# GELUs of two tiles in one round, and the token shift by DMA, in a windowed-attention pipeline

## What was changed

- The GELU and the first half of the up product of an even tile n and of tile n + 1 both run in round n + 6 (one tile a round, five behind, before). This holds for the first 12 tiles; the last 4 keep one a round.
- The second half of the up product, the gating, the down product, the second residual and the final norm of these tiles run seven rounds behind (five or six before). The second up product stands behind v, early in the round, and goes to bank 0; the first goes to bank 5 or 6 by the tile's parity.
- VectorE's gating stands ahead of the row statistics, and the first residual ahead of the mask.
- The five or six small products of TensorE that shifted the rows are gone. Three DMAs a tile write the shifted rows to SBUF tiles (three in turn), and VectorE takes statistics and norm from there.
- In odd rounds ScalarE copies the attention output ahead of the middle exponentials.
- Steps of the later blocks that are hung into these rounds move by some places; one load of later weights comes a round later.

```diff
+        PAIRED = N - 4
+        AHEAD = {"up0": lambda n: 6 - n % 2 if n < PAIRED else 5, "gelu": lambda n: 6 - n % 2 if n < PAIRED else 5}
+        for step in ("up1", "gated", "down", "second", "y_spread", "y"):
+            AHEAD[step] = lambda n: 7 if n < PAIRED else 6
+        def due(r, step, behind):
+            n = r - behind
+            return 0 <= n < N and (step not in AHEAD or AHEAD[step](n) == behind)
+        def opened(step, r):
+            return sum(1 for n in range(N) if n + AHEAD[step](n) < r)
-        PE_STEPS = (("shift", 5), ("x", 0), ("v", 1), ("kT", 2), ("q", 0), ("p0", 4), ("k", 0), ("p1", 4), ("down", 6),
-                    ("scores", 2), ("n", 5), ("values", 4), ("qT", 1), ("up0", 5), ("out", 4), ("up1", 5))
+        PE_STEPS = (("x", 0), ("v", 1), ("up1", 7), ("up1", 6), ("kT", 2), ("q", 0), ("p0", 4), ("k", 0), ("p1", 4), ("down", 7),
+                    ("down", 6), ("scores", 2), ("values", 4), ("n", 5), ("qT", 1), ("up0", 6), ("out", 4), ("up0", 5))
         ACT_STEPS = (("x", 0), ("v", 1), ("kT", 2), ("q", 0), ("exp0", 3), ("k", 0), ("exp1", 3), ("out", 4),
-                     ("exp2", 3), ("qT", 1), ("gelu", 5))
+                     ("exp2", 3), ("qT", 1), ("gelu", 6), ("gelu", 5))
+        ACT_ODD = (("x", 0), ("v", 1), ("kT", 2), ("q", 0), ("exp0", 3), ("k", 0), ("out", 4), ("exp1", 3),
+                   ("exp2", 3), ("qT", 1), ("gelu", 6), ("gelu", 5))
-        DVE_STEPS = (("spread", 5), ("kk", 1), ("n", 5), ("p0", 4), ("clip", 1), ("qq", 0), ("second", 6), ("p1", 4),
-                     ("y_spread", 6), ("q", 0), ("nT", 5), ("k", 0), ("masked", 2), ("sums", 3), ("first", 4),
-                     ("maxima", 2), ("gated", 5), ("y", 6))
-        POOL_STEPS = (("power", 5), ("k", 1), ("keep", 4), ("norms", 1), ("kn", 1), ("y", 6), ("p0", 3), ("q", 0),
+        DVE_STEPS = (("kk", 1), ("gated", 7), ("gated", 6), ("p0", 4), ("spread", 5), ("clip", 1), ("qq", 0), ("second", 7),
+                     ("second", 6), ("p1", 4), ("n", 5), ("y_spread", 7), ("y_spread", 6), ("q", 0), ("nT", 5), ("k", 0),
+                     ("first", 4), ("masked", 2), ("sums", 3), ("maxima", 2), ("y", 7), ("y", 6))
+        POOL_STEPS = (("k", 1), ("power", 5), ("keep", 4), ("norms", 1), ("kn", 1), ("y", 7), ("y", 6), ("p0", 3), ("q", 0),
                       ("p1", 3), ("top", 2))
...
-            def shift_rows(n):
-                ...
-                if j:
-                    mm(bank[0][:, half:D], moved[:, 1, :], x[:, t - 1, half:], start=True, stop=False)
-                pe.wait_ge(b_res, n + 1)
-                done = mm(bank[0][:, half:D], moved[:, 0, :], x[:, t, half:], start=not j, stop=True)
-                done = mm(bank[0][:, 0:half], ident[:, :], x[:, t, 0:half], start=True, stop=True)
-                done.then_inc(b_sh, 1)
...
             def up_proj(n, half):
                 pe.wait_ge(f_nT, n + 1)
-                pe.wait_ge(b_pTd[half], last(n + 2))
+                if half:
+                    pe.wait_ge(b_masked, last(n + 5))
+                    pe.wait_ge(f_u, n)
+                    out = bank[0]
+                else:
+                    pe.wait_ge(b_pTd[n % 2], last(n + AHEAD["up0"](n) - 3))
+                    out = bank[5 + n % 2]
...
             def turn_p(n, hp):
                 pe.wait_ge(b_div[hp], n + 1)
-                pe.wait_ge((f_gelu, f_u)[hp], max(n - 1, 0))
+                pe.wait_ge(f_gelu, opened("gelu", n + 4))
...
             def row_statistics(n):
-                dv.wait_ge(b_sh, n + 1)
-                spread(bank[0][:, 0:D], stat[n % 4], f_eps)
+                dv.wait_ge(ld_h[n % RH], h_in[n])
+                if n:
+                    dv.wait_ge(ld_edge[(n - 1) % RH], 16 * ((n - 1) // RH + 1))
+                ...
+                spread(hS[n % RH][:, :], stat[n % 4], f_eps)
...
             def normal_rows(n):
-                normal(nn[n % 2][:, :], bank[0][:, 0:D], stat[n % 4]).then_inc(f_n, 1)
+                normal(nn[n % 2][:, :], hS[n % RH][:, :], stat[n % 4]).then_inc(f_n, 1)
...
+                n = r - 4
+                if 0 <= n < N:
+                    sp.wait_ge(b_res, n + 1)
+                    sp.wait_ge(f_n, max(n - RH + 2, 0))
+                    sync.dma_start(hS[i][:, 0:half], x[:, t, 0:half]).then_inc(ld_h[i], 16)
+                    sync.dma_start(hS[i][1:P, half:], x[0:P - 1, t, half:]).then_inc(ld_h[i], 16)
+                    if n < N - 1:
+                        sync.dma_start(hS[i1][0:1, half:], x[P - 1:P, t, half:] if j < TPB - 1 else zrow[:, :]).then_inc(
+                            ld_edge[n % RH], 16)
...
-                elif r in (first + 5, first + 6):
+                elif r in (first + 6, first + 7):
```

More of the change, by code:

```diff
@@ L110, in program @@
         ident = sb("ident", [P, P])
-        moved = sb("moved", [P, 2, P])
         identb = sb("identb", [P, P], BF16)
@@ L642, in sync_a @@
             sync.dma_start(lower[:, :, :], T["c_lower"]).then_inc(ld_const, 16)
-            sync.dma_start(moved[:, :, :], T["c_moved"]).then_inc(ld_const, 16)
             for g in range(1, NP):
@@ L673, in program @@
         t2 = [rb(f"b_t2{i}", [P, INNER]) for i in range(2)]
-        RS, RV, RR = 4, 5, 3
+        RS, RV, RR, RH = 4, 5, 3, 3
         ss = [rb(f"b_ss{i}", [P, 2 * H1]) for i in range(RS)]
@@ L687, in program @@
         last_rows = ooT[1]
+        hS = [rb(f"f_h{i}", [P, D]) for i in range(RH)]
+        zrow = rb("f_zero", [1, D // 2])
         nn = [rb(f"f_n{i}", [P, D]) for i in range(2)]
@@ L715, in program @@
+        POOL_STEPS = (("k", 1), ("power", 5), ("keep", 4), ("norms", 1), ("kn", 1), ("y", 7), ("y", 6), ("p0", 3), ("q", 0),
                       ("p1", 3), ("top", 2))
-        va_in, va_sum = [], [0] * RV
+        va_in, va_sum, h_in, h_sum = [], [0] * RV, [], [0] * RH
         for n in range(N):
@@ L721, in program @@
             va_in.append(va_sum[n % RV])
+            h_sum[n % RH] += 16 * 2
+            h_in.append(h_sum[n % RH])
         b_xT, b_h, b_q, b_k, b_v = sem("b_xT"), sem("b_h"), sem("b_q"), sem("b_k"), sem("b_v")
@@ L734, in program @@
         ld_va = [sem(f"ld_va{i}") for i in range(RV)]
-        b_sh = sem("b_sh")
+        ld_h = [sem(f"ld_h{i}") for i in range(RH)]
+        ld_edge = [sem(f"ld_edge{i}") for i in range(RH)]
         f_eps, f_rstd = sem("f_eps"), sem("f_rstd")
@@ L819, in scores @@
                 pe.wait_ge(b_masked, n)
-                pe.wait_ge(f_n, max(n - 2, 0))
+                pe.wait_ge(f_u, max(n - 4, 0))
                 pe.wait_ge(a_dve, A_OVER + 1)
@@ L866, in turn_n @@
                 pe.wait_ge(f_n, n + 1)
-                pe.wait_ge(f_res, n)
+                pe.wait_ge(f_res, opened("second", n + 6))
                 tr(bank[7][:, NN], nn[n % 2][:, :], ident[:, :]).then_inc(f_nTT, 1)
@@ L873, in up_proj @@
                 pe.wait_ge(f_nT, n + 1)
-                pe.wait_ge(b_pTd[half], last(n + 2))
+                if half:
[5 more added lines that the diff above has]
+                    out = bank[5 + n % 2]
                 for c in range(3):
                     lo, w = (HID, 0)[half] + c * HCH, HIDC[c]
-                    done = mm(bank[5 + half][0:w, c * P:(c + 1) * P], w1[l][:, lo:lo + w], nT[n % 2][:, :],
-                              start=True, stop=True)
+                    done = mm(out[0:w, c * P:(c + 1) * P], w1[l][:, lo:lo + w], nT[n % 2][:, :], start=True, stop=True)
                 done.then_inc((f_g, f_a)[half], 1)
@@ L884, in down_proj @@
                 pe.wait_ge(f_u, n + 1)
-                pe.wait_ge(b_h, last(n + 7))
+                pe.wait_ge(b_h, last(n + AHEAD["down"](n) + 1))
+                pe.wait_ge(f_res, n)
                 for c in range(3):
@@ L902, in last_half @@
                     done.then_inc(a_later, 1)
-            STEP = {"shift": shift_rows, "x": turn_x, "q": project_q, "k": project_k, "v": project_v, "qT": turn_q, "kT": turn_k,
+            STEP = {"x": turn_x, "q": project_q, "k": project_k, "v": project_v, "qT": turn_q, "kT": turn_k,
                     "scores": scores, "p0": lambda n: turn_p(n, 0), "p1": lambda n: turn_p(n, 1), "values": values,
@@ L912, in tensor_b @@
                 for step, behind in PE_STEPS:
-                    if 0 <= r - behind < N:
+                    if due(r, step, behind):
                         STEP[step](r - behind)
@@ L926, in gelu @@
                 ac.wait_ge(f_g, n + 1)
+                ac.wait_ge(f_u, max(n - 1, 0))
                 for c in range(3):
                     w = HIDC[c]
-                    done = act.activation(gl[n % 2][0:w, c, :], bank[5][0:w, c * P:(c + 1) * P], ACTF.Gelu,
+                    done = act.activation(gl[n % 2][0:w, c, :], bank[5 + n % 2][0:w, c * P:(c + 1) * P], ACTF.Gelu,
                                           bias=b1[l][0:w, 3 + c:4 + c], scale=1.0)
@@ L993, in scalar_b @@
             for r in range(ROUNDS):
-                for step, behind in ACT_STEPS:
-                    if 0 <= r - behind < N:
```

(42 more changed lines are left out.)

## What the kernel has to compute

```python
def shift_token(t):
    t1, t2 = jnp.split(t, 2, axis=-1)
    t2 = jnp.pad(t2, ((0, 0), (1, 0), (0, 0)))[:, :-1]
    return jnp.concatenate([t1, t2], axis=-1)

def _layer(x, wqkv, qs, ksc, wo, lg, lb, w1, b1, w2, b2):
    h = shift_token(x)
    qkv = h @ wqkv
    ...
    o = local_attention(q, k, v)        # window 64, 8 heads of 64
    x = x + o @ wo
    h = shift_token(x)
    mu = h.mean(-1, keepdims=True)
    var = h.var(-1, keepdims=True)
    h = (h - mu) / jnp.sqrt(var + 1e-05) * lg + lb
    h = h @ w1 + b1
    a, g = jnp.split(h, 2, axis=-1)
    h = a * jax.nn.gelu(g, approximate=False)
    x = x + h @ w2 + b2
    return x
```

## The kernel as it stood

| | |
|---|---|
| time, median of 3 runs | 491.69 us (488.92 to 513.75) |
| the profiled execution's own time | 489.32 us |
| its span on the slowest core (core 2) | 487.5 us |
| TensorE busy in the span | 444.0 us (91%) |
| VectorE busy | 383.8 us (79%) |
| ScalarE busy | 365.0 us (75%) |
| GpSimd busy | 198.3 us (41%) |

### One profiled run, no edit

How to read it: one execution, slowest core, us unless ns; L and a number is a source line. 1 busy time by engine, 2 the same in 40 slices (tenths; PEclk the granted TensorE clock), 3 DMA queues, 4 the chain that set the end, 5 groups by cost and what they waited for, 6 DMA issues and landing times.

```text
span 487.5 us, 10827 instructions; the slowest of 8 cores (482.9 to 487.5 us)
## 1 busy us (share of the span) xinstructions
PE 444.0 (91%) x4064; PEld 278.1 (57%) x4064; DVE 383.8 (79%) x752; ACT 365.0 (75%) x825; POOL 198.3 (41%) x240
## 2 busy tenths in 40 slices
PE   5899999999999999988667999999998987879995
PEld 2364344444444353443346777777777876668995
DVE  6869898988888979518978989999999976776342
ACT  4448888888888878755666999999999996446451
POOL 8400000002111111217888888888888843220000
PEclk9969999999999999999999999999999999988999
DMA  6133335232000000002110100414451000000000
GB/s 153 27 51 49 46 46 143 90 108 118 2 2 0 1 1 2 2 6 55 26 24 23 24 23 13 129 38 126 123 146 41 14 1 1 1 1 0 3 7 5
DMA packets 19028, 20.39 MB, mean 42 GB/s; under 512 B 5204, under 2 KB 14208, under 8 KB 18592
## 3 DMA queue, kind: packets, MB, share of 16 engines
q1 hardware_dynamic: 18544, 19.51, 16.1%
q10 hardware_dynamic: 432, 0.20, 0.2%
HBM read 12.88 MB, written 0.13 MB: 27 GB/s over the span
## 4 chain that ended last, share of the span: by engine, by line
PE 48%; POOL 27%; issue 10%; DVE 9%; ACT 3%; DMA 1%; POOLq 0%; SPq 0%; DVEq 0%
PE psum L323 14%; PE psum L293 13%; POOL b_ss L1203 8%; POOL b_r L1191 7%; POOL b_p L1183 5%; DVE a_mx L517 5%; POOL b_r L1218 3%; PE psum L306 3%; PE psum L1525 2%; POOL stat L1178 2%; PE psum L392 2%; PE psum L1536 1%; PE psum L373 1%; PE psum L376 1%; PE psum L1490 1%
## 5 line engine op out<-in xcount | busy, mean ns | idle before, releaser
L517 DVE TENSOR_REDUCE a_mx<-psum 128x1 f32<-128x1024 f32 x128 | 155.5, 1224 | 25.7 <-PE psum L323 25.7
L424 ACT ACTIVATE a_p<-psum 128x512 f32<-128x512 f32 x256 | 139.1, 597 | 31.6 <-PE psum L306 19.0
L323 PE MATMUL psum<-a_k,a_q 64*128 64x512 f32 x256 | 94.6, 457 | 2.9 <-DVE a_mx L517 2.9
L306 PE MATMUL psum<-a_shifted,a_k 64*128 64x512 f32 x256 | 93.7, 446 | 0.2 <-ACT a_shifted L452 0.2
L293 PE MATMUL psum<-a_p,a_v 128*18 128x256 f32 x1024 | 79.8, 385 | 0.2 <-ACT a_oT L461 0.2
L323 PEld LDWEIGHTS psum<-a_k,a_q 64*128 64x128 f32 x256 | 39.4, 189 | 57.0 <-DVE a_mx L517 38.9
L570 POOL CAST a_nmax<-a_mx 128x8 fp32r<-128x8 f32 x16 | 3.2, 198 | 155.3 <-DVE a_mx L517 155.3
L945 ACT ACTIVATE b_p<-b_p,b_mx,b_ss 128x128 f32<-128x128 f32 x128 | 61.7, 484 | 3.4 <-POOL b_mx L1211 3.2
L1203 POOL TENSOR_TENSOR b_ss<-b_ss,minus_half 128x16 f32<-128x16 f32 x16 | 46.7, 2917 | 1.8 <-DVE b_ss L1036 1.1
L1191 POOL TENSOR_TENSOR b_r<-b_t 128x512 f32<-128x512 f32 x32 | 40.7, 1272 | 5.4 <-DVE b_t L1021 5.4
L1183 POOL TENSOR_TENSOR b_p<-b_p,b_rd 128x512 f32<-128x512 f32 x32 | 33.2, 1040 | 22.8 <-DVE b_rd L1089 22.8
(11 more groups left out here) (220 smaller groups left out, 931.6 us busy)
## 6 DMA issues: line engine op xcount, KB each, us to landing
b_va<-b_v SPq DMA_DIRECT2D x30, 128.0 KB, 2.3
b_rot<-in_c_rot SPq DMA_DIRECT2D x2, 1024.0 KB, 9.3
b_kT<-in_fc_w SPq DMA_DIRECT2D x8, 256.0 KB, 3.5
b_wqkv<-in_wqkv SPq DMA_DIRECT2D x2, 768.0 KB
b_rot<-in_c_rope SPq DMA_DIRECT2D x1, 1024.0 KB, 5.7
a_k<-a_hi SPq DMA_DIRECT2D x28, 32.0 KB
a_q<-a_hi SPq DMA_DIRECT2D x28, 32.0 KB
b_wqkv<-in_proj_w SPq DMA_DIRECT2D x3, 256.0 KB, 4.3
```

The source lines that it names most:

```text
L306: mm(out, krows[g][rows, kt * P:(kt + 1) * P], shifted[u % 2][rows, :], start=True, stop=True).then_inc(a_soon, 1)
L323: done = mm(out[i], qrows[g][rows, q0:q0 + P], krows[g][rows, i * BANK:(i + 1) * BANK], start=True, stop=True)
L424: act.activation(probs[t % PROBS][:, :], out, ACTF.Exp, scale=1.0 / float(DH0) ** 0.5).then_inc(a_act, 1)
L517: vec.reduce_max(mx[u % 2][:, qt, hh:hh + 1], psum[:, 2 * (k % 2):2 * (k % 2) + 2, :].rearrange("p a k -> p (a k)"), AXX).then_inc(a_dve, 1)
```

## Forecast, written ahead of the run

The prediction took ScalarE and TensorE, each about 10.9 us of an 11.09 us round in the local layers, as the shared bound. Gaining 0.7 us in each of twelve rounds, 8 us, gave 491.7 - 8 = 483.5 us, range 475 to 491.5.

## Measured

Change in run time: +3.9%.

The changed kernel took 509.76 us (median of 4 runs), the kernel before 491.65 us beside it: slower, ratio 1.0391 with a 95% interval of 1.0356 to 1.0425. One run of each kernel lay in a slower state of the chip (528.57 and 513.75 us) and is left out of the ratio. The profiled execution spans 506.0 us against 487.5, on core 2 in both kernels; rows are of that core where no other is named.

The account below looks back on a forecast made before the run.

Parts of the forecast that it names:

- The last sum of the prediction: Whole kernel: 491.7 us less the 8 us gained in the local layers, written as 483.5 us.
- the fill, the last four tiles and the stages around them stay as they are: Outside the twelve paired rounds of the local layers: no change in time was forecast.
- the 10.4 us a round, the 8 us of gain: Local layers: rounds fall from 11.09 to about 10.4 us, 0.7 us in each of twelve, 8 us in all.
- TensorE, forecast near 10.2: Local layers: without the shift, 0.7 us a round, TensorE's work falls from about 10.9 to 10.1 to 10.2 us.
- VectorE, forecast to keep its 9.9: Local layers: VectorE's wait for the GELU goes, but its 9.9 us of work a round stay.
- the next bound: Local layers, once ScalarE is relieved: TensorE near 10.2 us, VectorE near 9.9, and in-order queues that wait for each other.
- the spared loads: ScalarE, local layers: six pairs each spare two table loads of 1.28 us, 15.4 us in all, 1.28 us a round.
- ScalarE's work of 9.6 to 9.8 us a round: Local layers: ScalarE falls from about 10.9 us a round to this by 1.28 us of table loads.
- the gating waits no longer for the GELU: VectorE, local layers: the 0.92 us wait goes, as the tile is held to the next round.
- the shift by DMA is off the path: Local layers: the moved rows come by DMA a round ahead of their use; no size given.
- The way to 503 us: Local layers: late transfers and second residual stall VectorE about a microsecond in twelve rounds; slower by over 2% given 0.07.

## Looking back

### Why the prediction was wrong

The forecast was 483.5 us, 8 us faster; the kernel took 509.76, 18.1 us slower. (The last sum of the prediction, 491.7 - 8, gives 483.7; the slip is of no weight.)

The main cause is the drain, the rounds in which the last tiles leave the pipeline. From the first residual of tile 13 to the second residual of tile 15 the kernel before took 32.30 us and the changed one 48.14: 15.84 of the 18.5 us between the two profiled executions. The prediction's step that failed is its sentence that the fill, the last four tiles and the stages around them stay as they are; it put them at nothing without a reason. Three things were shown in the drain:

- The hand-over from pairs to single tiles puts the back halves (second up product, gating, down product, second residual) of two tiles, 11 and 12, into one round, the one from tile 13's first residual to tile 14's. They go through one PSUM bank and one slot of the down product, ahead of tile 14's own copies in VectorE's queue. With the steps of the next blocks moved behind the last tile, that round took 17.39 us with pairs and 11.71 us without, and the kernel 523.94 and 519.38 us. On core 0, where TensorE's mean granted clock in that round lay higher (0.88 and 1.00, against 0.60 and 0.77), it took 14.52 and 9.83 us.
- Steps of the next blocks were hung at new places, because the tiles' last norm comes a round later, and hold up the tiles. With all of them behind the last tile in both kernels the difference between after and before is 12.65 us instead of 18.1 (523.94 against 511.29), and the round from tile 14 to 15 falls from 13.00 to 9.07 us. With every tile single and those steps at their new places, the round from tile 13 to 14 took 14.97 us, against 11.71 with them behind the last tile: TensorE waited 3.25 us for ScalarE's copy of a transposed tile of the next block.
- The second up product and the gating of the last tiles stand a round later, and the gating ahead of the next tile's statistics. With the last three tiles' second up product and gating back in the round of the first up product, the stretch from tile 15's first residual to its second fell from 18.86 to 13.83 us and the kernel to 505.82. With the next blocks' steps out of the way the same stretch fell as well, to 12.84 us.

These overlap and are not to be added up. Taken away one after the other, with the clock's part in them, they tell this on the profiled core, from the first residual of tile 13 to the second of tile 15: of the 15.84 us, 8.4 were left with the next blocks' steps behind the last tile in both kernels (39.30 against 30.86), and 2.8 when the pairs were gone from the changed one too (33.65).

TensorE's clock takes part. It was granted at 0.50, the 1.2 GHz level, from 430 to 440 us, against 0.81 in the kernel before, after a stretch in which TensorE had stood still more (busy for 2.54 of 4 us, against 3.44). Half an up product (six records of TensorE), 0.82 to 0.91 us in neighbouring rounds, then takes 1.32 to 1.49. On core 5 the clock was full throughout the drain in both kernels, and the drain took 43.22 us against 32.28: 10.94 us are lost with no fall of the clock, and the 4.9 us more on the slowest core go with it.

The second step that failed is the 10.4 us a round, the 8 us of gain. The steady rounds took 11.01 and 11.55 us in turn, 11.28 on average, against 11.09. ScalarE was relieved as predicted, from 10.88 to 9.70 us of work a round. TensorE, forecast near 10.2, came to 10.46, and VectorE, forecast to keep its 9.9, rose from 10.04 to 10.49, most of it by one small instruction, the clip of the square sums, which took 0.31 us on average before and 0.75 after. The prediction took the next bound from such busy times and missed a ring of dependences as long as the round, across engines that work through their queues in order: VectorE's reciprocal, four instructions of GpSimd (two divisions, two additions), clip, sum of squares, second copy of the probabilities, TensorE's values, ScalarE's copy, out product, first residual, mask, reciprocal, 11.01 us. The new order on VectorE put the row statistics between the two copies of the probabilities, and the clip behind them met GpSimd's second addition. Moving only the clip behind the second copy took it back to 0.16 us, the pair of rounds from 22.56 to 21.73 us and the kernel to 506.0. Without pairs, both table loads back in every round, the rounds were 11.00 to 11.09 us: the spared loads were worth nothing in this order. Even with the clip moved a round took 10.87 us on average, not 10.4; what sets it then was not sought.

What was right: the spared loads, 1.28 us each, and ScalarE's work of 9.6 to 9.8 us a round; the gating waits no longer for the GELU, whose 0.92 us are gone; the shift by DMA is off the path, with one wait of 0.2 us from 260 to 380 us and none from 400 to 460. The way to 503 us that the prediction named, late transfers and a late second residual that cost a microsecond in each of twelve rounds, did not happen; that the time came near it, by another way, is chance.

For a change of table set the Trainium skill, "ScalarE: Activation LUTs", section "What ACT_TABLE_LOAD costs", states about 1283 ns for the load and some 1380 ns more for a drain. The trace agrees with the load (1.28 us) and shows no drain around it: the GELU starts 0.02 us after its load's end (303.34 + 1.28 and 304.64), and the load for the exponentials 0.02 us after the end of ScalarE's instruction ahead of it (307.90 + 0.60 and 308.52), so here the measurement decides.

Left open: round 5, in which the pipeline fills (from tile 0's first residual to tile 1's), grew by 2.76 us (11.08 to 13.84). In it VectorE's norm of the block before waits 2.31 us for GpSimd and lasts 1.29 us, against 1.57 and 0.35 us in the kernel before; this is read from the traces and not tested. Putting the first residual back behind the mask gave 504.95 us, and most of that gain was not in the steady rounds where it was looked for.

### What to carry to other kernels

When one engine of a pipeline is relieved, look for the ring of dependences that closes in one round, across in-order queues, and add up its pieces; here busy shares near 93% on TensorE and VectorE did not name it. A schedule that lets one set of tiles run later than the rest has to catch up somewhere; here that fell into the drain, where nothing else covered it and two tiles queued for single buffers. When the tiles' last steps move, whatever is hung into the drain has to be placed again, on every engine.

### What the runs showed of the hardware that was not expected

A small instruction of VectorE can last as long as the instruction of GpSimd beside it: the clip, a maximum with a constant on 128x16, took 164 ns on average where it stood clear of GpSimd's addition of 128x512, and 590 or 910 ns when it met it, ending within 0.1 us of the addition's end. This is booked as busy, not as waiting. The final norm of a tile (128x128, SBUF to SBUF) did the same in the drain: 1.19 us at 407.22 while GpSimd divided until 408.34 (406.30 + 2.04), against 0.34 us elsewhere.

The Trainium skill, "SBUF — State Buffer", section "Who interferes with whom", says that a `tensor_scalar`, which the clip and the norm are, can run in a mode of VectorE that takes a port pair shared with GpSimd, and that the one which comes second is then blocked until the other's whole instruction is done. The trace agrees for the division and the addition: the ends above lie together. For GpSimd's power of 128x16 it does not, and there the measurement decides; the timeline of the kernel after, GpSimd and VectorE:

```profile
310.82 2.92 POOL L1225 TENSOR_TENSOR b_ss<-b_ss,minus_half 128x16 f32<-128x16 f32 x1
...
311.46 0.33 DVE L1060 TENSOR_SCALAR f_n<-f_h,stat 128x128 f32<-128x128 f32 x1
```

VectorE's norm of 128x128 (the one ahead of the up product, SBUF to SBUF like the final norm) ran its 0.33 us inside GpSimd's 2.92 us, and so it did in every steady round.
